# A graph layer on one core: routing and the shared expert moved into the graph MLP step, tile by tile

### What does this kernel compute?

```python
xn = layernorm(x)
agg = segment_sum(xn[src], dst, 6250)
gin = relu(relu((xn + agg) @ W1 + b1) @ W2 + b2)             # the graph MLP
x = x + gin + attention(xn)
x2 = layernorm(x)                                           # [6250, 512]

def bank_residual(x2, Wr, br, W1, b1, W2, b2):              # top-1, 8 experts, CAP places each
    probs = softmax(x2 @ Wr + br)
    expert, gate = argmax(probs), max(probs)
    oneh = one_hot(expert, 8)
    pos = (cumsum(oneh, axis=0) * oneh).sum(-1) - 1         # place among the rows of its expert
    keep = pos < CAP
    buf = zeros(8 * CAP, 512).at[expert * CAP + pos].add(x2 where keep)
    h = gelu(buf @ W1[e] + b1[e]);  out = h @ W2[e] + b2[e] # hidden size 256
    return out[slot] * (gate * keep)[:, None]

shared = gelu(x2 @ Ws1 + bs1) @ Ws2 + bs2                   # hidden size 256
x = x + shared + bank_residual(x2, sp) + bank_residual(x2, fq)
```

### What does the change do?

The whole of routing is done tile by tile in the graph MLP stage. Each expert of a bank gets a fixed region of slots (`REGION`, 50 tiles of rows), so that a row's slot needs only the count of earlier rows of its expert: `hots` finds the expert of each row of a tile, `place` counts with two small matmuls (rows of this tile before it, and rows of earlier tiles, summed in `taken`), `slots` makes the slot number, and GpSimd scatters the normalized tile at once. `shared_up` and `shared_down` run the shared expert on the transposed tile that the router already has, in the same step, for tiles 0 to 41; the last seven tiles are run behind the loop. The gates are written in two parts beside the rows of `base_rows`, which grows by two columns, and are gathered with them. Zeroed rows are stored only at the tail of each region (16 stores, addresses read from a table on the chip) and to seven tiles a bank; the experts read their slot tiles by addresses from a table. The gathered rows of the expert stage have four buffers instead of two, and the ring of gathered edge rows has four places instead of eight in this stage.

```diff
+ROW = D + 1
+BASE = D + BANKS
+STAGES = 7
+READY = TILES - STAGES
+GATED = (0, 40, TILES)
+REGION = (TILES + 1) * P
+BANK_SLOTS = E * REGION + (E - 1) * P
+MLP_RING = 4
+CONSTS = 11
+ROUTE_CONSTS = CONSTS + 5
...
+        hs_t = [part(work, 11920 + 256 * k, [FC, P]) for k in range(2)]
+        stage = [part(work, 4096 + ROW * k, [ROW]) for k in range(STAGES)]
...
+            def base_store(t):
+                sp.wait_ge(shared_added, t + 1)
+                sp.dma_start(base_rows[rows_of(t), 0:D], agg_tile(t)).then_inc(base_stored, 16)
...
+            for b in range(BANKS):
+                pad = b * BANK_SLOTS + E * REGION
+                sp.dma_start(slot_x[pad:pad + (E - 1) * P, :].rearrange("(t p) d -> p t d", p=P),
+                             repeat(no_token[:, :], E - 1)).then_inc(zeros_stored, 16)
             over = EXPERT_W // D
-            with sp.Fori(0, E) as e:
-                for k in range(over):
-                    base_store(e * over + k)
-                hold(base_stored, e * (16 * over) + 16 * over)
-                weights_load(0, e)
-            with sp.Fori(E * over, TILES) as t:
-                base_store(t)
-            sp.wait_ge(base_stored, 16 * TILES)
+            for t in range(TILES):
+                if t + X_BUFS < TILES:
+                    rest_load(t + X_BUFS)
+                done = t - 2
+                if 0 <= done < READY:
+                    base_store(done)
+                    if done % over == over - 1 and done < E * over:
+                        sp.wait_ge(base_stored, 16 * (done + 1))
+                        weights_load(0, done // over)
+            gates_store(0)
+
+
+            sp.wait_ge(routed, 1)
+            for n in range(EE):
+                at = sp.value_load(tail_at[0:1, n:n + 1], min_val=0, max_val=BANKS * BANK_SLOTS - P)
+                sp.dma_start(slot_x[bass.ds(at, P), :], no_token[:, :]).then_inc(zeros_stored, 16)
...
             def slot_load(j, k):
-                sp.dma_start(sx[k], slot_x[rows_of(j), :]).then_inc(sx_landed[k], 16)
+                at = sp.value_load(row_at[0:1, bass.ds(j, 1)], min_val=0, max_val=BANKS * BANK_SLOTS - P)
+                sp.dma_start(sx[k], slot_x[bass.ds(at, P), :]).then_inc(sx_landed[k], 16)
...
             for k in range(UNROLL):
                 slot_load(k, k)
+            for t in range(READY, TILES):
+                base_store(t)
...
-            for t in range(TILES):
-                if t + RING < TILES:
-                    rows_gather(WROWS + RING + t)
-                pool.wait_ge(var_ready, t + 1)
-                if t == 0:
-                    for k in range(ATT_BUFS):
-                        pool.wait_ge(att_stored[k], 16 * len(range(k, TILES, ATT_BUFS)))
-                pool.tensor_tensor(rs_all[:, t:t + 1], var2, minus_half[:, :], ALU.pow).then_inc(rs_ready, 1)
-
...
-            def scatter(t, k, _):
-                pool.wait_ge(staged, t * 3 + 3)
-                pool.sem_inc(pool_mark, 1)
+            def scatter(t):
+                k = t % STAGES
+                pool.wait_ge(xm_ready, t + 1)
+                pool.wait_ge(token_set, t + 1)
+                pool.wait_ge(slot_ready, t + 1)
                 for b in range(BANKS):
                     pool.indirect_dma_start(
                         out=slot_x[:, :],
                         out_offset=bass.IndirectOffsetOnAxis(ap=slot_now[:, 2 * k + b:2 * k + b + 1], axis=0),
                         in_=stage[k], in_offset=None, bounds_check=last_slot, oob_is_err=False
                     ).then_inc(scattered[k], 16)
-                if not isinstance(t, int) or t >= 3:
-                    add_bias(t - 3)
-
-            each_stage(pool, scatter)
...
+            for b in range(BANKS):
+                made.done(pool.memset(taken[:, b * E:(b + 1) * E], float(EE * REGION // P + b * (E - 1))))
...
+            for t in range(TILES):
+                if t + MLP_RING < TILES:
+                    rows_gather(WROWS + MLP_RING + t)
+                pool.wait_ge(var_ready, t + 1)
+                pool.tensor_tensor(rs_all[:, t:t + 1], var2, minus_half[:, :], ALU.pow).then_inc(rs_ready, 1)
+                if t >= 2:
+                    scatter(t - 2)
+                pool.wait_ge(xm_ready, t + 1)
+                if t == 0:
+                    pool.wait_ge(ws_landed, 16 * 4)
+                pool.tensor_tensor(agg_tile(t), agg_tile(t), bs2_row, ALU.add).then_inc(bias_added, 1)
+            scatter(TILES - 2)
+            scatter(TILES - 1)
+
...
             def tokens_in(g, k, of):
-                pool.wait_ge(token_ready, g * (2 * UNROLL) + (2 * k + 2))
-
+                pool.wait_ge(token_ready, g * UNROLL + (k + 1))
+                pool.wait_ge(y_scattered[k], g * 16 + Y_FROM[k])
+                pool.sem_inc(pool_mark, 1)
+                pool.indirect_dma_start(out=o_in[k], out_offset=None, in_=of[:, :],
+                                        in_offset=bass.IndirectOffsetOnAxis(ap=token_now[k], axis=0),
+                                        bounds_check=last_row, oob_is_err=False).then_inc(o_landed[k], 16)
...
+            def tokens_out(g, k, to, last, n):
                 pool.wait_ge(e_out, g * UNROLL + (k + 1))
...
+                                        in_=o_in[k][:, 0:n], in_offset=None,
+                                        bounds_check=last, oob_is_err=False).then_inc(y_scattered[k], 16)
...
+            def shared_gelu(t):
+                act.wait_ge(sh_up, t + 1)
+                if t >= 2:
+                    act.wait_ge(sh_down, t - 1)
+                of = bank[6 if t < READY else LATE_UP[(t - READY) % 2]]
+                for m in range(FC):
+                    act.activation(hs_t[t % 2][:, m, :], of[:, m * P:(m + 1) * P], ACT.Gelu,
+                                   bias=bs1_col[:, m:m + 1]).then_inc(sh_act, 1)
...
             for t in range(TILES):
                 if t >= 2:
                     turned_xm(t - 2)
                 relu(t)
+                if 2 <= t < READY + 2:
+                    shared_gelu(t - 2)
                 if t + 1 < TILES:
                     turned_hidden(t + 1)
+                if t >= 1:
+                    token_column(t - 1)
...
+            def place(t):
+                pe.wait_ge(hot_ready, t + 1)
+                if t >= 1:
+                    pe.wait_ge(place_read, t)
+                if t == TILES - 1:
+                    pe.matmul(bank[3][:, EE:2 * EE], ones16[:, :], hot16, start=True, stop=False)
+                    pe.matmul(bank[3][:, EE:2 * EE], ones16[:, :], taken, start=False, stop=True)
+                pe.matmul(bank[3][:, 0:EE], prefix16[:, :], hot16, start=True, stop=False)
+                pe.matmul(bank[3][:, 0:EE], ones16[:, :], taken, start=False, stop=True).then_inc(place_done, 1)
+
+            def shared_up(t):
+                if t < READY:
+                    to, of = bank[6], xm_t
+                    pe.wait_ge(sh_act, FC * t)
+                else:
+                    to, of = bank[LATE_UP[(t - READY) % 2]], late_t(t)
+                    pe.wait_ge(xm_t_ready, turns_of(t, late=True))
+                    pe.wait_ge(sh_act, FC * (t - (t > READY)))
+                for m in range(FC):
+                    last = product(to[:, m * P:(m + 1) * P],
+                                   [ws1_sb[:, n, m * P:(m + 1) * P] for n in range(KC)], [of[:, n, :] for n in range(KC)])
+                last.then_inc(sh_up, 1)
+
+            def shared_down(t):
+                late = t - READY
+                pe.wait_ge(sh_act, t * FC + FC)
+                pe.wait_ge(shared_added, t if late < 0 else READY if late < len(LATE_DOWN) else t - len(LATE_DOWN) + 1)
+                product(bank[7 if late < 0 else LATE_DOWN[late % len(LATE_DOWN)]][:, :],
+                        [hs_t[t % 2][:, m, :] for m in range(FC)],
+                        [ws2_sb[:, m, :] for m in range(FC)]).then_inc(sh_down, 1)
...
             pe.wait_ge(att_kept, TILES)
...
                 if t >= 2:
-                    if t == 2:
-                        pe.wait_ge(wr_landed, 16 * 4)
                     router(t - 2)
+                if 2 <= t < READY + 2:
+                    shared_up(t - 2)
                 if t + 2 < TILES:
                     segment(WROWS + t + 2)
...
                 gin_down(t)
+                if t >= 2:
+                    place(t - 2)
                 if t >= 1:
                     turn_xm(t - 1)
+                if 2 <= t < READY + 2:
+                    shared_down(t - 2)
+
...
             router(TILES - 2)
+            turn_late(READY)
+            shared_up(READY)
+            turn_late(READY + 1)
+            pe.wait_ge(up_act, TILES * KC)
+            shared_up(READY + 1)
             turn_xm(TILES - 1)
+            pe.wait_ge(gin_kept, TILES)
+            shared_down(READY)
+            place(TILES - 2)
             router(TILES - 1)
-
-
-            pe.wait_ge(route_own, ROUTE_HOT)
-            half = TILES * EE // 2
```

(168 more changed lines are left out.)

404 lines of the change are left out of this document (179 added, 225 removed).

### What does the profiler show before the change?

One profiled execution on the slowest core, in us unless ns is written; L12 is line 12 of the kernel. 1 busy time (PEld: TensorE's weight loads), 2 busy tenths in 40 slices (PEclk: granted clock), 3 DMA queues, 4 the chain that ended last, 5 costly groups with the idle time before them and its releaser, 6 DMA issues.

```text
span 2361.1 us, 37240 instructions
## 1 busy us (share of the span) xinstructions
PE 2206.1 (93%) x10448; PEld 1350.9 (57%) x10449; DVE 1382.7 (59%) x2612; ACT 590.1 (25%) x1414; POOL 1386.1 (59%) x1360
## 2 busy tenths in 40 slices
PE   1599999999999999999999999999599999999998
PEld 0244444444444444444467777777377676776776
DVE  8566666666777766666545555444644435554554
ACT  6522222222111111211122222222122233332332
POOL 5677777777777777777722222210377735554554
PEclk7799999999999999999999999999699989999999
DMA  9888888888888878888644444445387577665664
GB/s 359 275 296 266 267 264 260 261 259 258 258 280 275 283 239 301 267 259 265 208 144 136 130 137 139 131 132 168 101 267 258 199 249 234 217 182 172 200 192 139
DMA packets 235053, 526.90 MB, mean 223 GB/s; under 512 B 45398, under 2 KB 54102, under 8 KB 234672
## 3 DMA queue, kind: packets, MB, share of 16 engines
q0 software_dynamic: 96416, 282.22, 38.8%
q1 hardware_dynamic: 138512, 243.14, 30.4%
HBM read 409.20 MB, written 149.76 MB: 237 GB/s over the span
## 4 chain that ended last, share of the span: by engine, by line
PE 88%; DMA 3%; DVE 3%; issue 2%; POOL 2%; ACT 1%; SPq 0%; DVEq 0%; POOLq 0%; ACTq 0%
PE bank L1022 60%; PE bank L1101 15%; PE bank L1143 7%; PE bank L1016 6%; DMA edge_node<-base_rows,work 1%; DMA work<-q_rows 1%; ACT arena L830 1%; ACT work L823 1%; DMA arena<-in_x_dram 1%; POOL work L726 0%; POOL work L707 0%; DVE work L1365 0%; DMA arena<-in_L_ffn_b_fq_dram 0%; DMA work<-xn_pair,edge_src 0%; POOL rstd L698 0%
## 5 line engine op out<-in xcount | busy, mean ns | idle before, releaser
L726 POOL DMA_INDIRECT work<-xn_pair,edge_src x882 | 920.8, 1044 | 284.4 <-issue 243.1
L1022 PE MATMUL bank<-arena,work 128*128 128x512 f32 (+1 forms) x2016 | 924.3, 597 | 21.1 <-ACT work L823 21.1
L1022 PEld LDWEIGHTS bank<-arena,work 128*128 128x128 f32 x2016 | 368.4, 191 | 389.3 <-issue 337.7
L1022 PE MATMUL bank<-work 128*128 128x128 f32 (+1 forms) x3164 | 455.8, 296 | 17.6 <-DVE work L1820 9.0
L1022 PEld LDWEIGHTS bank<-work 128*128 128x128 f32 x3164 | 401.1, 195 | 122.4 <-issue 118.1
L1402 DVE TENSOR_TENSOR arena<-bank,arena 128x512 f32 x392 | 270.3, 690 | 302.8 <-PE bank L1101 289.5
L1101 PE MATMUL bank<-work 128*128 128x512 f16 x1764 | 438.2, 380 | 8.2 <-issue 6.9
L823 ACT ACTIVATE work<-bank 128x512 f32<-128x512 f32 x410 | 239.3, 596 | 534.9 <-PE bank L1016 524.5
L1101 PEld LDWEIGHTS bank<-work 128*128 128x128 f16 x1764 | 172.3, 100 | 249.7 <-issue 122.9
L1016 PE MATMUL bank<-ident,work 128*128 128x128 f32 x1436 | 218.8, 276 | 33.5 <-DVE work L1764 17.1
L1016 PEld LDWEIGHTS bank<-ident,work 128*128 128x128 f32 x1436 | 176.5, 143 | 90.4 <-issue 51.3
(11 more groups left out here) (169 smaller groups left out, 1559.8 us busy)
## 6 DMA issues: line engine op xcount, KB each, us to landing
slot_x<-work SPq DMA_DIRECT2D x56, 515.0 KB, 4.9
work<-slot_x SPq DMA_DIRECT2D x112, 257.5 KB, 3.0
work<-xn_pair SPq DMA_DIRECT2D x95, 256.0 KB, 4.9
work<-xn_pair,edge_src POOLq DMA_INDIRECT x882, 4.5
q_rows<-work SPq DMA_DIRECT2D x49, 256.0 KB, 3.8
k_rows<-work SPq DMA_DIRECT2D x49, 256.0 KB, 3.4
work<-k_rows SPq DMA_DIRECT2D x49, 256.0 KB, 4.2
work<-q_rows SPq DMA_DIRECT2D x49, 256.0 KB, 4.3
```

The costliest lines, as they stand in the source:

```text
L726: pool.indirect_dma_start(out=to, out_offset=None, in_=xn_pair[:, :], in_offset=bass.IndirectOffsetOnAxis(ap=index, axis=0), bounds_check= ...
L1022: last = pe.matmul(to, s, m, start=c == 0, stop=c == len(stationary) - 1)
```

### How long did it take before?

| | before |
|---|---|
| time, median of 3 runs | 2362.54 us (2361.3 to 2363.12) |
| the profiled execution: time, span | 2362.78 us, 2361.1 us |
| TensorE busy | 2206.1 us (93%) |
| VectorE, ScalarE, GpSimd busy | 1382.7 us (59%), 590.1 us (25%), 1386.1 us (59%) |
| mean granted TensorE clock | 0.973 of full speed |
| chain that ended last | TensorE 88%, DMA 3%, VectorE 3% |
| DMA moved | 526.90 MB, mean 223 GB/s |

### Faster or slower?

Faster: a run takes 1.2% less time than it did.

| | before | changed |
|---|---|---|
| time, median | 2361.92 us (2356.81 to 2363.12, 4 runs) | 2332.57 us (2327.85 to 2334.9, 4 runs) |
| ratio, 95% interval | 1 | 0.9877 [0.9854, 0.99] |
| the profiled execution: time, span | 2362.78, 2361.1 us | 2334.56, 2332.8 us |

The changed kernel is about 29 us faster, where 63 were forecast. Page of the changed kernel: span, busy times, the TensorE row and its clock in 40 slices, the chain of waits.

The account below looks back on a forecast made before the run. TensorE was taken to bound the kernel where the change acts; 147 + 7 + 43 = 197 us replace 255.9, 59 less, and buffers save 4: 2362.5 - 63 = about 2300 us, range 2268 to 2330.

Parts of the forecast that it names:

- 63 were forecast: Whole kernel: 59 us less from moving routing and shared tiles, plus 4 us from the experts' buffers, giving about 2300 us.
- the routing gap: From the last MLP product to the experts' steady beat: 255.9 us, of which 171.5 are products needed anyway; 197 replace it.
- The MLP step: Graph MLP loop: TensorE still bounds the step at 13.2 us, VectorE works 7.7 and GpSimd has room.
- 147 + 7 = 154: MLP loop: 42 shared tiles at 3.50 us add 147 us, 98 small placing matmuls some 7, an estimate.
- The rival in which the handshakes for the placing don't fit: MLP step: takes 15 us instead of 13.2, 88 us come back, about 2388 us; slower was given 0.06.
- The tail: Last MLP product to the experts' steady beat: 8.3 us to last router, some 20, then 14.2, together about 43.
- the 20 us: Behind the last router: some 20 us, an estimate, for the last slots, the tables and sixteen tail stores.
- seven shared tiles: Behind the MLP loop: the last seven shared tiles, 24.5 us, run under the tail's 43 us.
- Four buffers for the gathered rows: Expert stage: four buffers may take 4 us more from the experts.

### Why was the prediction right in direction and wrong in size?

**The outcome and its main cause.** The kernel went from 2361.92 to 2332.57 us, ratio 0.9877 [0.9854, 0.99]. It is faster because the routing gap and the second pass over the tiles are gone: between the last product of the MLP loop and the third slot tile of the experts lay 257.6 us before, and now lie 70.9, while the MLP loop ends 157.4 us later. It gained only half of what was forecast, and the largest part of the shortfall, some 15 us, is the sixteen stores that mark the ends of the experts' regions, 4.2 MB: in this kernel they can't begin before the last tile is routed and must land before the first slot load. With these stores made early, at addresses written down beforehand for this one input, the kernel took 2316.11 us, ratio 0.9812 [0.9795, 0.9828]. With the whole rows stored early in the same way, and sixteen stores of 4 bytes a row instead of 2052 kept behind the loop, it took 2322.82 us, ratio 0.9839 [0.9823, 0.9856].

**The MLP step: right.** The forecast was that TensorE would still bound the step, at 13.2 us, with VectorE at 7.7. Measured: 13.23 us, TensorE busy throughout, VectorE 7.87, GpSimd 5.96. The loop ended 157.4 us later where 147 + 7 = 154 were expected; the 3 us between them are less than the 6 us by which this end differs between profiled executions of the changed kernel and its variants. The rival in which the handshakes for the placing don't fit and the step takes 15 us didn't happen: no wait of TensorE for the placing shows in the step.

**The tail: the step that failed.** The forecast put 43 us between the last MLP product and the steady beat of the experts: 8.3 to the last router, some 20 for the last slots, the tables and the sixteen stores, and 14.2 from the first slot load, as before. To the same point it took 69.2 us (70.9 to the third tile's products, less 1.72 for the product that stands ahead of them in the beat):
- to the last router 11.9 instead of 8.3: late shared products stand between the steps of the last tile on TensorE;
- from there to the first slot load 35.9 instead of 20: 4.3 to the slots, 18.5 for sixteen reads of an address and issues of a store, 12.2 until the last store landed, 0.8 to issue the load. This is the mis-sized term: the forecast gave the 20 us as an estimate without a row and named no bytes. With the stores made early, 20.6 us still lay between the last router and the first slot load. So the slots and the tables take the 20 us by themselves, and the sixteen stores were in effect put at nothing, where they cost 15.3 us of this stretch;
- from the first slot load to the beat 21.4 instead of 14.2: before, the base stores had landed when the slot loads began; now seven of them (1.8 MB) go out between the slot loads and the bias rows, and TensorE waits 9.0 us for a VectorE that waits for those rows. The clock has a part: after the standstill of 12.3 us the granted clock was 0.75 in the window, and the work ahead of the third slot tile's products took 11.3 us; with the token column alone stored behind the loop, TensorE had waited only 2.1 us, the clock was 1.00 and the same work took 9.1 us.

The forecast also let seven shared tiles run under the tail, at 24.5 us. They do run there, but 24.5 = 7 x 3.50 leaves out their transposes (0.44 us a tile in the forecast's own row), and the last of them go at 4.9 us a tile (first products at 1823.19, 1828.09, 1832.98 and 1837.87), since TensorE waits 0.69 us in each for ScalarE's copy of the turned tile. They end 38.4 us after the last MLP product. So, without a wait for the slot tiles, TensorE could not have begun the third one before about 38.4 + 9.1 = 47.5 us, an estimate (45.8 to the point that the forecast's 43 us mean). With the stores early it was 54.5.

**Bytes, reads or order.** The chain of waits names the sixteen reads (18.5 us) as much as the last landing (12.2 us). The runs separate them. Bytes gone, reads kept: 9 us less time, and TensorE's wait for the first slot load falls from 12.3 to 2.1 us. Reads halved, by giving eight of the stores to GpSimd, bytes kept: 2 us less, within the uncertainty, and the wait is still 8.5 us. SyncE's first slot loads show the same (start, us; the changed kernel, then half of the reads, then bytes gone, then neither reads nor bytes):

```profile
1852.79 4.06 SPq L652 DMA_DIRECT2D work<-slot_x  x4
1852.09 3.69 SPq L653 DMA_DIRECT2D work<-slot_x  x4
1844.01 3.69 SPq L658 DMA_DIRECT2D work<-slot_x  x4
1834.09 3.73 SPq L653 DMA_DIRECT2D work<-slot_x  x4
```

From the end of the last router (1816.94, 1819.96, 1818.84 and 1813.52) these are 35.9, 32.1, 25.2 and 20.6 us. So of 15.3 us some 10.7 go with the bytes, and 4.6 with the reads and issues that are left without them; with the bytes kept, half of the reads made up 3.8. Each of these is read from one profiled execution.

The order of the queue brought less. Bias rows loaded ahead of the last base stores, tail stores kept: 2.6 us less, within the uncertainty; the wait for the rows fell to 1.5 us and that for the slot load rose to 14.2. Both early stores and bias rows first: 2315.87 us, no better than early stores alone, as VectorE then waits for gathered token rows behind the late base stores. So most of the tail's loss to these stores is what the DMA engines must move before the first slot load, and a change of order mostly chose where the wait shows. The Trainium skill (DMA: Bandwidth & Descriptors, section "Anatomy of one DMA — SWDGE (gpsimd) path") gives a transfer about 2.0 us plus its bytes at 436 GB/s, for transfers that GpSimd issues; by that a tail store of 256.5 KB, taken alone, would land in 2.6 us, an estimate. The trace has a median of 9.5 us for these stores, with the engines full, so the measurement decides.

**The experts: no gain seen.** Four buffers for the gathered rows were to bring 4 us, a term without a row; from the third tile to the end it took 456.9 us against 455.9 before. TensorE's waits in the steady part were for VectorE's copy of weights in both kernels, 9.0 us in all before (from 1903 us) and 10.2 after (from 1885 us):

```profile
PE bank L1022 <- DVE work L1820: 9.0, 4, 4.8
PE bank L1057 <- DVE work L1871: 10.2, 5, 4.8
```

In each kernel one wait of 4.8 us stands behind the bias rows of the second bank. The others, 4.2 us before and 5.4 us after, stand where VectorE, ahead of its copy, had waited for gathered rows; so the gathers hold TensorE up with four buffers as they did with two. Two steps of the chain of waits, one of before and one of the changed kernel:

```profile
1941.08 7.44 DMA edge_node<-base_rows,work
...
1952.11 7.32 DMA work<-base_rows,work
```

Some 2.8 us of the 456.9 are the restart behind the wait of 9.0 us: the third tile's first sixteen products took 3.78 us, where with the tail stores early, at a granted clock of 1.00, they took 2.05 (with the turn and the twenty products behind them 3.78 + 0.85 + 4.18 us, where 2.05 + 0.44 + 3.50 is the pace at that clock). In that execution the same part took 452.4 us, 3.4 less than before. No run changed the buffers alone, so what they bring stays open.

Summed up, of the 63 - 28 = 35 us by which the profiled executions fell short of the forecast, the tail has 26, the MLP loop 3 and the experts 5. Of the tail's 26, the runs show the part of the sixteen stores; the parts of the late shared tiles, of the base stores and of the clock are read from the traces, and no run changed the late tiles or the base stores' bytes. Why the tail stores move only 170 GB/s with the DMA engines full was not tried and stays open.

### What carries over to other kernels?

Work that is moved off a serial stage leaves the part of it that needs the last tile; price that remnant by its own transfers, in bytes at the rate seen in the trace, and not by its instructions. Stores that were free under a long loop, as the zeroing was here, can set the time when they move behind its end. Where the DMA engines were full, changing the order of a queue mostly moved a wait; taking bytes out of the stretch removed it.

### What did the runs show of the hardware that was not expected?

The tail stores kept the sixteen DMA engines full at half the rate of the loads that follow. DMA issues of the changed kernel, from 1800 to 1890 us (KB each, median us to landing):

```profile
slot_x<-work SPq DMA_DIRECT2D x16, 256.5 KB, 9.5
...
base_rows<-arena SPq DMA_DIRECT2D x7, 256.0 KB, 6.3
```

In the 22 us of these stores the DMA share was 1.00 at 170 GB/s; in the 9 us of loads behind them 0.94 at 348 GB/s. Over the whole kernel a base store of 256 KB landed in 3.6 us; here it took 6.3 and a tail store 9.5. In the kernel before, stores of zeroed rows of 2060 bytes, 515 KB each and spread over the MLP loop, landed in a median of 4.9 us; so a row length just above 2048 bytes does not by itself explain the 9.5 us for half as many bytes.

A read of an address from the chip's memory with the store that uses it took SyncE (1839.82 - 1821.28) / 16 = 1.16 us.

A VectorE operation on 16 columns took 1.3 us in each MLP step. Groups of the changed kernel, 1400 to 1500 us:

```profile
L1734 DVE TENSOR_TENSOR work<-work 128x16 f32<-128x16 f32 x8 | 10.4, 1302 | 0.3
L796 POOL TENSOR_TENSOR arena<-arena 128x512 f32<-128x512 f32 x8 | 10.4, 1297 | 0.0
...
L1735 DVE TENSOR_TENSOR work<-work 128x16 f32<-128x16 f32 x7 | 1.2, 176 | 0.2
```

L1734 and L1735 have the same shape and take 1302 and 176 ns. In the step looked at, L1734 ran from 1432.59 to 1433.89 us and GpSimd's bias addition from 1432.55 to 1433.84: VectorE came free when GpSimd did. The Trainium skill (GPSIMD Engine Reference, section "Specifications") says that GpSimd shares its interfaces to the on-chip memory with VectorE and contends with instructions that have two inputs there, as L1734 has; the trace agrees, 1.13 us a step. It costs nothing here, since TensorE bounds the step.
